# Reordering the software-pipelined steps of a two-block transformer kernel on all five engines

## What was changed

Only the five lists of steps change; no step is added or taken away. A step with a greater lag at the head of a list stands, for its unit, right behind the tail of the pass before.

```diff
 TENSOR_STEPS = [
-    ("project", 0, 0), ("mix", 0, 2), ("mix", 1, 2), ("nback", 0, 1), ("mix", 2, 2), ("spread", 0, 1),
-    ("project", 1, 0), ("mix", 3, 2), ("score", 0, 1), ("score", 1, 1), ("out", 0, 2), ("project", 2, 0),
-    ("mean", 0, 2), ("vo", 1, 1), ("var", 0, 2), ("project", 3, 0), ("rows", 0, 2), ("xturn", 0, 1), ("vo", 2, 1),
-    ("hid", 0, 2), ("sums", 0, 0), ("refill", 0, 0), ("nturn", 0, 0), ("down", 0, 2), ("vo", 0, 0), ("vo", 3, 1),
+    ("vo", 0, 1), ("project", 0, 0), ("mix", 0, 2), ("mix", 1, 2), ("nback", 0, 1), ("mix", 2, 2), ("spread", 0, 1),
+    ("mix", 3, 2), ("project", 1, 0), ("score", 0, 1), ("score", 1, 1), ("out", 0, 2), ("vo", 1, 1), ("mean", 0, 2),
+    ("project", 2, 0), ("var", 0, 2), ("project", 3, 0), ("rows", 0, 2), ("vo", 2, 1), ("xturn", 0, 1), ("hid", 0, 2),
+    ("sums", 0, 0), ("refill", 0, 0), ("nturn", 0, 0), ("down", 0, 2), ("vo", 3, 1),
 ]
 VECTOR_STEPS = [
-    ("split", 0, 2), ("split", 1, 2), ("split", 2, 2), ("split", 3, 2),
-    ("keyed", 0, 2), ("sine", 0, 1), ("cosine", 0, 1), ("max", 0, 2), ("sine", 1, 1), ("lower", 0, 2), ("max", 1, 2),
-    ("lower", 1, 2), ("cosine", 1, 1), ("x1", 0, 3), ("sine", 2, 1), ("psum", 0, 2), ("veps", 0, 3), ("cosine", 2, 1),
-    ("psum", 1, 2), ("gain", 0, 3), ("inverse", 0, 2), ("sine", 3, 1), ("inverse", 1, 2), ("cosine", 3, 1),
-    ("flip", 0, 2), ("flip", 1, 2), ("gated", 0, 3), ("gated", 1, 3), ("gated", 2, 3), ("floor", 0, 1), ("new", 0, 3),
+    ("split", 0, 2), ("split", 1, 2), ("split", 2, 2), ("split", 3, 2), ("sine", 0, 1), ("keyed", 0, 2),
+    ("cosine", 0, 1), ("sine", 1, 1), ("max", 0, 2), ("lower", 0, 2), ("cosine", 1, 1), ("max", 1, 2),
+    ("lower", 1, 2), ("psum", 0, 2), ("x1", 0, 3), ("sine", 2, 1), ("veps", 0, 3), ("cosine", 2, 1), ("psum", 1, 2),
+    ("gain", 0, 3), ("inverse", 0, 2), ("sine", 3, 1), ("inverse", 1, 2), ("cosine", 3, 1), ("flip", 0, 2),
+    ("flip", 1, 2), ("gated", 0, 3), ("gated", 1, 3), ("gated", 2, 3), ("floor", 0, 1), ("new", 0, 3),
 ]
 SCALAR_STEPS = [
-    ("square", 0, 0), ("exp", 0, 1), ("exp", 1, 1), ("center", 0, 2), ("xsq", 0, 2), ("square", 1, 0), ("vocopy", 1, 1),
-    ("square", 2, 0), ("bias", 0, 2), ("xcopy", 0, 1), ("square", 3, 0), ("vocopy", 2, 1), ("gelu", 0, 2),
-    ("gelu", 1, 2), ("nevac", 0, 0), ("gelu", 2, 2), ("move", 0, 1), ("move", 1, 1), ("zcopy", 0, 1), ("vocopy", 3, 1),
-    ("vocopy", 0, 0), ("zcopy", 1, 1), ("nrows", 0, 0), ("zcopy", 2, 1), ("zcopy", 3, 1),
+    ("zcopy", 3, 2), ("square", 0, 0), ("exp", 0, 1), ("square", 1, 0), ("xsq", 0, 2), ("center", 0, 2),
+    ("exp", 1, 1), ("vocopy", 1, 1), ("square", 2, 0), ("bias", 0, 2), ("vocopy", 2, 1), ("xcopy", 0, 1),
+    ("square", 3, 0), ("gelu", 0, 2), ("gelu", 1, 2), ("nevac", 0, 0), ("gelu", 2, 2), ("move", 1, 1), ("move", 0, 1),
+    ("vocopy", 0, 0), ("vocopy", 3, 1), ("zcopy", 0, 1), ("zcopy", 1, 1), ("nrows", 0, 0), ("zcopy", 2, 1),
 ]
 GPSIMD_STEPS = [
-    ("add", 0, 0), ("add", 1, 0), ("add", 2, 0), ("add", 3, 0), ("nroot", 0, 0), ("nroot", 1, 0), ("scale", 0, 0), ("scale", 1, 0), ("power", 0, 1),
-    ("pnorm", 0, 0), ("pnorm", 1, 0),
+    ("add", 1, 0), ("add", 0, 0), ("nroot", 0, 0), ("add", 3, 0), ("add", 2, 0), ("nroot", 1, 0), ("scale", 0, 0),
+    ("scale", 1, 0), ("power", 0, 1), ("pnorm", 0, 0), ("pnorm", 1, 0),
 ]
 SYNC_STEPS = [
-    ("swap", 1, 3), ("swap", 2, 3), ("swap", 3, 3), ("swap", 0, 2),
+    ("swap", 3, 4), ("swap", 1, 3), ("swap", 0, 3), ("swap", 2, 3),
 ]
```

## What the kernel has to compute

```python
x = x + layernorm(attn_ref(layernorm(x)))          # 16 heads of 8, causal
x = x + layernorm(ffn_ref(layernorm(x)))

def ffn_ref(x):
    for i in range(6):
        x = attn_layer(shift_tokens(x), Wqkv[i], q_scale[i], k_scale[i], Wo[i]) + x
        x = ffn_layer(shift_tokens(x), ln_g[i], ln_b[i], W1[i], b1[i], W2[i], b2[i]) + x

def attn_layer(x, Wqkv, qs, ksc, Wo):              # 16 heads of 64, window 32
    q, k, v = split(x @ Wqkv)
    q, k = l2norm(q) * qs, l2norm(k) * ksc
    q = q * cos * scale + rotate_half(q) * sin * scale
    k = k * cos / scale + rotate_half(k) * sin / scale
    return local_attention(q, k, v) @ Wo           # each query sees its block of 32 and the one before

def ffn_layer(x, g, bln, W1, b1, W2, b2):
    xn = (x - mean) / sqrt(var + 1e-5) * g + bln
    a, gate = split(xn @ W1 + b1)
    return a * gelu(gate) @ W2 + b2
```

## Where the time went without the edit

| what | before |
|---|---|
| median of 3 runs | 613.82 us |
| profiled execution, own time | 610.3 us |
| span of its slowest core | 608.6 us (cores: 602.1 to 608.6) |
| TensorE matmul busy | 500.2 us, 82% of the span |
| VectorE, ScalarE, GpSimd busy | 349.3, 310.4, 300.4 us |
| TensorE busy between 300 and 400 us | 89.14 us of 100, granted clock 1.00 |
| one sine or cosine product (VectorE, L761) | 674 ns, 144 of them |
| one power on 16 columns (GpSimd, L492) | 2909 ns, 36 of them |
| one query or key add (GpSimd, L474) | about 1270 ns, 72 of them |

### One profiled run, no edit

One profiled execution on the slowest core, in us unless ns is written; L12 is line 12 of the kernel. 1 busy time (PEld: TensorE's weight loads), 2 busy tenths in 40 slices (PEclk: granted clock), 3 DMA queues, 4 the chain that ended last, 5 costly groups with the idle time before them and its releaser, 6 DMA issues.

```text
span 608.6 us, 12852 instructions; the slowest of 8 cores (602.1 to 608.6 us)
## 1 busy us (share of the span) xinstructions
PE 500.2 (82%) x5153; PEld 332.2 (55%) x5153; DVE 349.3 (57%) x811; ACT 310.4 (51%) x625; POOL 300.4 (49%) x261
## 2 busy tenths in 40 slices
PE   3679985688898888989889898898988999988472
PEld 1232324455675656757567574676746766564342
DVE  3577726374564856548465584745747466573403
ACT  2234541134656556475664746647466564665520
POOL 6001221746738466383664827658275573846201
PEclk9686877859999999999999999999999999898886
DMA  7600000611215102151021510214202101010000
GB/s 143 194 2 0 2 1 9 199 70 36 70 54 156 71 29 79 40 169 68 23 87 37 168 62 23 96 37 145 82 25 99 37 36 53 18 72 2 1 1 13
DMA packets 31544, 38.15 MB, mean 63 GB/s; under 512 B 4142, under 2 KB 20428, under 8 KB 30716
## 3 DMA queue, kind: packets, MB, share of 16 engines
q1 hardware_dynamic: 31484, 37.32, 19.4%
HBM read 18.24 MB, written 0.20 MB: 30 GB/s over the span
## 4 chain that ended last, share of the span: by engine, by line
PE 60%; DVE 12%; POOL 11%; ACT 11%; issue 5%; DMA 1%; POOLq 0%; SPq 0%; DVEq 0%; ACTq 0%
PE ps L1126 11%; PE ps L1120 8%; PE ps L1058 7%; PE ps L1109 6%; PE ps L1149 4%; PE ps L988 3%; POOL rnorm L492 3%; POOL q_hat L474 3%; DVE arena L761 2%; ACT L611 2%; POOL k_hat L474 2%; DVE a_nmax L694 2%; PE ps L893 2%; PE ps L944 2%; PE ps L866 2%
## 5 line engine op out<-in xcount | busy, mean ns | idle before, releaser
L492 POOL TENSOR_TENSOR rnorm<-n_x,minus_half 128x16 f32<-128x16 f32 x36 | 104.2, 2909 | 0.0
L761 DVE TENSOR_TENSOR arena<-ps,rot_l 128x512 f32<-128x512 f32 x144 | 95.2, 674 | 9.1 <-PE ps L1058 9.0
L481 POOL TENSOR_TENSOR prob<-prob,rnorm 128x512 f32<-128x512 f32 x36 | 37.7, 1048 | 106.9 <-DVE prob L790 106.9
L1058 PE MATMUL ps<-xs,w_qk_sb 128*128 128x128 f32 x576 | 83.7, 291 | 5.9 <-ACT arena L557 2.8
L1058 PEld LDWEIGHTS ps<-xs,w_qk_sb 128*128 128x128 f32 x576 | 74.7, 200 | 13.7 <-issue 5.2
L590 ACT ACTIVATE arena<-ps 128x512 f32<-128x512 f32 x72 | 43.0, 598 | 76.2 <-PE ps L1120 76.2
L1120 PE MATMUL ps<-pt,xtk 128*128 128x512 f32 x144 | 76.6, 639 | 6.4 <-ACT pt L585 6.4
L1126 PE MATMUL ps<-arena,vo 128*128 128x128 f32 x576 | 69.1, 278 | 0.7 <-ACT arena L590 0.7
L1126 PEld LDWEIGHTS ps<-arena,vo 128*128 128x128 f32 x576 | 65.7, 192 | 3.1 <-ACT arena L590 1.5
L557 ACT ACTIVATE arena<-ps 128x512 f32<-128x512 f32 x72 | 43.1, 598 | 40.1 <-DVE arena L761 40.1
L585 ACT ACTIVATE pt<-pt_away 32x256 f32<-32x256 f32 x144 | 59.6, 414 | 2.1
(11 more groups left out here) (141 smaller groups left out, 804.1 us busy)
## 6 DMA issues: line engine op xcount, KB each, us to landing
arena<-arena SPq DMA_DIRECT2D x144, 128.0 KB, 2.1
w_qk_sb<-in_dram SPq DMA_DIRECT2D x6, 1024.0 KB, 5.9
w_vt_sb<-in_dram SPq DMA_DIRECT2D x6, 512.0 KB, 4.3
w_o_sb<-in_dram SPq DMA_DIRECT2D x6, 512.0 KB, 5.5
w_sb<-in_dram SPq DMA_DIRECT2D x6, 341.0 KB
rot<-in_dram SPq DMA_DIRECT2D x1, 768.0 KB, 8.0
w_sb<-in_dram SPq DMA_DIRECT2D x6, 128.0 KB
arena<-in_dram SPq DMA_DIRECT2D x1, 512.0 KB, 4.7
```

The lines of the kernel that those rows point to most:

```text
L481: nc.gpsimd.tensor_tensor(probs, probs, each_head(by), ALU.mult).then_inc(scaled.sem, 1)
L492: nc.gpsimd.tensor_tensor(rnorm[:, u % 2, heads], n_x[:, u % 2, heads], minus_half[:, :], ALU.pow).then_inc(n_rooted.sem, 1)
L761: nc.vector.tensor_tensor(t12[:, n, part, :].rearrange("p (c n) -> p c n", n=P), ps_r[use_of("r", ("project", n, u))[0] % 2].rearrange("p ...
L1058: ins = nc.tensor.matmul(ps_r[at % 2][:, P * j:P * (j + 1)], w_qk_sb[:, layer % 2, 4 * n + j, :], xs[:, WIN + P * tile:WIN + P * (tile + 1 ...
```

## Timing with the edit

The kernel now needs 2.1% more time.

The changed kernel takes 626.03 us (median of 4 runs, 624.08 to 628.19), the kernel before 613.81 us in the same comparison. The ratio is 1.0209, 95% interval 1.018 to 1.0237: 12 us slower, where 4 us faster had been forecast. Medians in this document are over all executions, while ratios and intervals leave out those in which the cores of one die ran slower (two of ten in the first experiment, one of four in the third, three of 13 of the kernel before beside them); without these the three medians are 613.3, 607.4 and 614.5 us.

The account below looks back on a forecast made before the run. The prediction took TensorE's queue of matmuls, plus 2 to 3 us of waits per pass, as the bound. From 613.8 us it took off 7.9 at "nback" and added 3.6 for the later gain: 609.5 us, range 603 to 617.

Parts of the forecast that it names:

- TensorE's queue sets the pass: A pass of 24 to 26 us is TensorE's matmuls plus 2 to 3 us of waits; only closing a wait pays.
- The norms would come about 1.5 us sooner: On GpSimd, the first power ahead of the query adds shortens the wait at "nback"; with the product's copy, 7.9 us less.
- The copy of the product: Placed ahead of the first mix copy, it no longer holds "nback"; its wait is part of the 7.9 us.
- The moved first product and the last mix copy: The product stays where it was in TensorE's stream, and the last mix copy stays too; no time assigned.
- The third projection: On TensorE, its move opens about 0.65 us ahead of "mean" and covers 0.69 us ahead of "var"; these cancel.
- The gain: The third sine just before the variance's epsilon delays it about 0.3 us; counted 0.2 us over 18 passes, 3.6 us.
- The strongest way to slower: ScalarE's moves to the transposed probabilities hold the mixes, little is won at "nback": about 621 us; slower in all 0.23.

Follow-up runs that it names:

- the first experiment: The changed kernel with only the first power on GpSimd put back behind the two query adds; 614.2 us, ratio to the kernel before 1.002.
- the third: The changed kernel with both powers on GpSimd ahead of the query adds; 607.54 us, ratio to the kernel before 0.9884.

## Afterwards

### Why the prediction was wrong

The main cause: moving the first power of 2.9 us on GpSimd ahead of the two query adds put VectorE's first two split operations (L742 and L744, which cut the norms into bf16 parts) under those adds, and there each takes 1.23 and 1.19 us instead of 0.19 and 0.18 us, in all 18 passes. With that one move undone the changed kernel takes 614.2 us (ratio to before 1.002, interval 0.9978 to 1.0062); with that one move made alone in the kernel before, it takes 627.58 us (1.0231), as slow as the whole change. With the first power just as early but the second right behind it, so that the splits run beside a power, they take 0.18 us and the kernel 607.54 us.

The points of the prediction, one by one:

- TensorE's queue sets the pass, and what counts is which of its waits closes or opens. This held: the lost time can be read from TensorE's waits, 13.5 us ahead of "nback" (L1082, the step that turns the norms back) in thirteen passes where 5.7 us had been.
- The norms would come about 1.5 us sooner, for the power no longer waits for the adds, and that would win 7.9 us. **This is the step that failed.** The power did start sooner, but the sum took the splits at their 0.2 us of before, without asking what GpSimd would now do beside them. From the floored sums to the last split it took 5.90 us, 0.6 more than before, instead of the 3.8 that 1.5 us less would give. With both powers ahead of the query adds, so that the splits run beside the second power, it took 3.85 us and the kernel 607.54 us (ratio 0.9884), near the 609.5 us forecast, though gains that were not forecast are in it. So the step was right about the dependence and wrong to put the effect of the adds on VectorE's work beside them at nothing. It also read its pass too simply: there the norms were ready at 322.29, and what released "nback" was the copy of a product (L548) that ended at 322.44.
- The copy of the product, moved ahead of the first mix copy, would no longer hold "nback": this held. It had held it for 3.0 us in eight of thirteen passes, and in none of the traces with that move does TensorE wait for it there from 220 to 560 us. With the first power behind the adds the wait for the norms takes its place in part (5.3 us in nine passes, where 2.7 us in four had been).
- The moved first product and the last mix copy would change nothing: their place in the engines' streams is the same, so there was nothing to measure.
- The third projection, moved from ahead of "mean" (the centring of the second norm, L1134) to ahead of "var" (its sum of squares, L1138): opening 0.65 us ahead of "mean" and closing 0.69 us ahead of "var" would cancel. The two did change places (a new wait of 0.78 us at "mean"; no wait at "var"), and in a pass without products "var" comes only 0.05 us later against the scores and "mean" than before.
- The gain (L838, the scaling by the norm's reciprocal root) would slip by 0.3 us, 3.6 us in all, as the third sine comes just ahead of the epsilon step (L834). The mechanism was right, the size too small for what this exchange costs: with the third projection put back ahead of "mean", and the power's place put back too, the kernel took 606.37 us, 7.8 us less than with the power's place alone, and a pass without products took 25.13 instead of 25.64 us. Against the kernel before, the slip in the changed kernel is indeed 0.3 us in a pass without products (the row transpose ahead of the gain starts 1.71 us after "var" instead of 1.45), because other moves give something back on the way.
- What is left of the change, without the early power and without that exchange of projection and "mean", is better than before by 8.3 us (606.37 against 614.64, ratio 0.9881, interval 0.9827 to 0.9935). Most of that was not forecast. In its trace a pass with products is 0.87 us shorter than before (25.54 against 26.41 us), one without 0.2 us (25.13 against 25.3). Which of the remaining moves brings it was not tried one by one. In a pass with products (those that have "vo" products behind the scores) 0.5 us of it lies between "var" and the hidden layer (2.95 us instead of 3.45), where a product now stands ahead of the turned activations and TensorE no longer waits for their bank; the rest lies between the down product and "nback" (5.37 us instead of 5.76), where the product's copy no longer comes last.

So the sum is: rest of the change -8.3, exchange +7.8, early power +11.8 (626.03 less 614.2), together 11.3 of the 12.2 us measured on another occasion. Each term is a difference of two medians and uncertain by 3 to 4 us. The lengths of the passes, taken 13 and 5 times, give about 7, 8 and 12 us for the same terms, so the order of the causes doesn't hang on that noise.

The strongest way to slower that was named, with ScalarE's moves of the transposed probabilities holding the mixes, was not what happened: in the changed kernel TensorE waits only 0.8 us for them in thirteen passes.

Why the splits stretch: both read SBUF only and write SBUF (a cast with one input, a subtraction with two), and in all 18 passes each ended 0.02 to 0.07 us behind the end of the add beside it, which looks like standing still until the add ends and not like running slowly. The adds kept their 2.49 us for two. The Trainium skill, "SBUF — State Buffer", section "Who interferes with whom", says that VectorE's second pair of SBUF ports is shared with GpSimd as an exclusive lock, that a VectorE instruction with two SBUF inputs contends with a GpSimd instruction that reads SBUF, and that a VectorE cast in a two-port mode contends with GpSimd, whichever issues first holding the pair for its whole instruction. For the adds the trace agrees: the two-input subtraction was held 1.19 us, and the cast 1.23 us, to the adds' ends; whether this cast runs in a two-port mode no run shows. For the power it does not: it reads SBUF too and lasts 2.91 us, yet the splits beside it took 0.17 to 0.19 us, and there the measurement decides. That the ports are what is shared was not measured apart from this pattern.

Other VectorE operations ran beside GpSimd's adds at full speed. In the trace before, the floored sums took 0.19 us and the last gated product 0.35 us while a query add was under way (both read PSUM), and the 32x32 transposes, with one SBUF input, took 0.40 us beside the key adds, as they do where no add runs:

```profile
313.61 2.50 POOL L474 TENSOR_TENSOR k_hat<-arena 128x512 f32<-128x512 f32 x2
...
313.78 0.40 DVE L804 STREAM_TRANSPOSE pt_away<-prob 128x256 f32<-128x256 f32 x1
...
316.33 0.35 DVE L842 SCALAR_TENSOR_TENSOR gate<-ps,vec,gate 85x128 f32<-85x128 f32 x1 [0.38 <-ACT gate L611]
```

### What to carry to other kernels

When an order of steps on GpSimd is changed, list which VectorE instructions come to run beside which GpSimd instruction, and price each pair by a row in which that pair overlaps, not by its duration elsewhere. Short VectorE casts and two-input steps on SBUF operands that lie on the critical path should not fall under wide elementwise GpSimd work such as these adds of 512 columns; a later place for that work, here both powers first and then the adds, kept the early start and gave 607.5 us instead of 626. Such a loss does not show as a wait of VectorE but as a longer duration of its instruction, so comparing the mean duration of the same line in two profiles finds it. And a change with many moves is to be split: this one held two losses of about 12 and 8 us and a gain of about 8 us, which its total doesn't show.

### What the runs showed of the hardware

- A power of 128 x 16 elements on GpSimd takes 2.91 us but did not hold up VectorE's casts and subtractions beside it (0.17 to 0.19 us each, in every trace), while an add of 128 x 512 elements of 1.25 us stopped them until its end. In this kernel what counts beside VectorE is not how long GpSimd is busy but with what.
- The stop is nearly free of variation: 1228 to 1239 ns over the 18 casts of the changed kernel's slowest core, for a cast that beside a power takes 182 to 192 ns.
- The time up to the first unit's norms varies by several microseconds with the same code: the first split starts at 113.0 to 117.4 us on the eight cores of the kernel before, and at 113.3 to 121.2 us on those of the changed kernel. The granted clock of that stretch goes with it only in part: from 50 to 120 us it is 0.73 in the trace whose first split starts at 121.2 us, but 0.82 both in one that starts at 113.8 and in one that starts at 118.1. From 200 to 550 us the clock is 0.99 to 1.00 in all six traces, so passes are the better measure of an order than the whole span.
